# A DLRM tower on one core: the last field rows of the last tile are loaded by SyncE, with four places for ids

## The chip, the core and the metric

The kernel runs on one core of a Trainium2 chip. Its engines work in parallel and meet through semaphores: TensorE (PE, with PEld for its weight loads), VectorE (DVE), ScalarE (ACT), GpSimd (POOL) and SyncE (SP). SP computes nothing; it issues transfers and waits. The metric is the device time of one execution in microseconds (us). A measurement is the median of several executions.

## What is computed

For each of 2048 samples, 26 rows of 128 numbers are taken from 26 tables, and with one dense row they make 27 vectors. The products of every pair of them (351 numbers) and the dense row, twice, go through three layers of weights:

```python
e = jnp.stack([tbl_0[ids[:, 0]], ..., tbl_25[ids[:, 25]]], axis=1)     # 2048 x 26 x 128
combined = jnp.concatenate([dense_output[:, None, :], e], axis=1)      # 27 vectors of 128
interactions = jnp.einsum('bfd,bgd->bfg', combined, combined)
z = concatenate([dense_output, interactions[:, iu, ju]])               # iu < ju: 351 pairs
h = concatenate([z, dense_output])
h = jnp.maximum(h @ W_top1 + b_top1, 0.0)                              # 607 -> 512
h = jnp.maximum(h @ W_top2 + b_top2, 0.0)                              # 512 -> 256
y = h @ W_top3                                                         # 256 -> 1
```

## The kernel before

The 2048 samples are cut into 8 pairs of tiles (`PAIRS`), 256 samples to a pair, 128 to a tile; the tiles of a pair are u = 0 and u = 1. The line numbers are those of the kernel before.

**How rows come in.** Nine or ten of the 26 fields have small tables. They are looked up on PE: DVE makes a one-hot matrix of the sample ids (`make_onehot`, L524), PE multiplies it with the table (`look_up`, L732 and L737), ACT copies the sums into `features` (L655). The other fields are gathered: POOL issues one indirect transfer of 128 rows for each field of each tile (L485) into `rows[u]`, PE transposes the rows (`transpose_rows`, L752) and ACT copies them into `features` (L603). The fields of a tile are gathered in five groups: groups 0 to 3 of four fields, and group 4 of one, field 11 (`EXTRA_FIELD`). In pairs 3 and 4 field 11 is looked up on PE and group 4 falls away. In all there are 268 gathers, in tile order, each waiting until the buffer it writes was transposed one pair earlier.

**Ids for the one-hot matrices.** SP loads them with 38 transfers (`load_ids`, L382), each for one or two lookups, into `ID_PLACES` = 5 places in turn. Load n may be issued when the one-hots of load n - 5 have been made. A pair has four or five such loads (pair 1 has seven, pair 7 two).

**The loop over pairs.** In step s, PE makes the products within the tiles of pair s (`multiply_features`, L780: one for u = 0, one for u = 1, 64 matmuls each into the two banks `g_bank`), and between them the layers of pair s - 1: layer 1 (`layer1_dense`, L799, and `layer1_interactions`, L811), layer 2 (`layer2`, L826, two halves m) and layer 3 (L832). After the second product comes the lookup and transposing work for pair s + 1 (`fill_features`). DVE and ACT copy the products out of the banks into `blocks` (L538 and L615). DVE's order in step s is: the copies for u = 0, the first three one-hot chunks of pair s + 1, two small products for the output of pair s - 1 (L543 and L547), the copies for u = 1, the other chunks of pair s + 1.

**SP in step s** (`step`, L432) stores the output of pair s - 1 (L429), waits for the copies into `blocks`, moves them into the packed layout `z` with nine transfers (L441), loads `dense` (L403) after layer 1 of pair s - 1, loads `dense_feature` (L399) and then the ids of pair s + 2 (L382). SP takes its instructions strictly in order. After the last step it waits for layer 1 of pair 6 (L456), loads `dense` for pair 7, and moves `z` for u = 0 (L460, nine transfers) and, with POOL, for u = 1 (L465, four; L493, five).

**The last pair** has no next pair to prepare. PE runs: transposes of groups 0 and 1 of tile u = 1, the first half of layer 2 of pair 6, transposes of groups 2 and 3, the second half of layer 2, the transpose of group 4, the products of u = 1, layer 3 of pair 6, and then both tiles of pair 7 one after the other through layers 1 to 3 (the loop at L888). ACT copies in the same order; it also applies the activation of layer 2 (`relu2`, L629) between the copies of the transposes.

Of the kernel before, what the change touches and what calls it, by code (L numbers as in the profile page):

```python
# [23 lines left out]
BATCH, FIELDS, D = 2048, 26, 128  # L24
# [136 lines left out]


ID_LOADS = plan_ids()
ID_PLACES = 5

EARLY_LOADS = 2
ID_COLS = 2 * PAIR
# [28 lines left out]
    return NGRP * (2 * s + u) - 2 * extras_before(s) - u * is_extra(s)  # L196


def build(nc, ids_gather, ids_onehot, dense_t, tables, identity,
          w_pairs, w_dense, b1, w2, b2, w3, y_out):  # L200
    f32, f32r, i32, i16 = mybir.dt.float32, mybir.dt.float32r, mybir.dt.int32, mybir.dt.int16
    ALU, ACT = mybir.AluOpType, mybir.ActivationFunctionType
# [1 line left out]
    with ExitStack() as ctx:  # L204
# [33 lines left out]
        hidden2 = sbuf("hidden2", [128, M2, PAIR], f32)  # L238
        y_row = sbuf("y_row", [1, PAIR], f32)
        ones = sbuf("ones", [128, 1], f32)  # L240

        w1ab = hidden1[:, :, :].rearrange("p m c -> p (m c)").rearrange("p (a n) -> p a n", a=2)

# [74 lines left out]
        gathered = [[sem(f"gathered{u}_{g}") for g in range(NGRP)] for u in range(2)]  # L318
        ids_loaded = [sem(f"ids_loaded{i}") for i in range(ID_PLACES)]
        row_idx_made = sem("row_idx_made")  # L320
        row_number_ready = sem("row_number_ready")
        ident_loaded = sem("ident_loaded")
        dense_feature_loaded = sem("dense_feature_loaded")
# [50 lines left out]
        @block.sync  # L374
        def _(sp):
            def load_ids(n):
                if n >= ID_PLACES:
                    s, _, end = ID_LOADS[n - ID_PLACES]
                    sp.wait_ge(onehot_made, chunks_of(s, end - 1)[-1] + 1)
                begin = sum(load_width(m) for m in range(n))  # L380
                place, width = ID_COLS * (n % ID_PLACES), load_width(n)
                sp.dma_start(ids[:, place:place + width], ids_onehot[0:1, begin:begin + width].broadcast_to([128, width])  # L382
                             ).then_inc(ids_loaded[n % ID_PLACES], 16)

            def load_ids_of(s, some=slice(None)):
                for n in [n for n, load in enumerate(ID_LOADS) if load[0] == s][some]:
                    load_ids(n)

            sp.dma_start(index[:, 0:1, :], ids_gather[:, 0:1, :]).then_inc(index_loaded[0], 16)
            load_ids(0)  # L390
            load_ids(1)
            sp.sem_inc(y_stored, 16)

            def load_table(k):
                sp.dma_start(table_raw[k][:, :, :], tables[TABLE_FIELDS[k]].rearrange("(p t) d -> p t d", t=KTS[k])
                             ).then_inc(table_loaded[k], 16)

            def load_dense_feature(pair):
                sp.dma_start(dense_feature[:, :], dense_t[:, bass.ds(pair * PAIR, PAIR)]  # L399
                             ).then_inc(dense_feature_loaded, 16)  # L400

            def load_dense(pair):
                sp.dma_start(dense[:, :], dense_t[:, bass.ds(pair * PAIR, PAIR)]).then_inc(dense_loaded, 16)  # L403

            for k in range(K1H):
                load_table(k)
                if k in (1, 3, 5):
                    load_ids((k + 3) // 2)
                if k == 2:
                    sp.dma_start(index[:, 1:, :], ids_gather[:, 1:, :]).then_inc(index_loaded[1], 16)  # L410
                if k == 3:
                    sp.dma_start(ident[:, :], identity).then_inc(ident_loaded, 16)
                if k == 5:
                    load_dense_feature(0)
            load_table(K1H)
            load_ids_of(1, slice(0, EARLY_LOADS))
            sp.wait_ge(dense_placed, 1)
            load_dense_feature(1)
            sp.dma_start(w1z[0:ZROWS, :, :], w_pairs).then_inc(w1z_loaded, 16)
            sp.dma_start(w1ab, w_dense.rearrange("a p n -> p a n")).then_inc(w1ab_loaded, 16)  # L420
            sp.dma_start(w2s[:, :, :], w2.rearrange("(k p) n -> p k n", p=128)).then_inc(tail_weights_loaded, 16)
            sp.dma_start(w3s[:, :], w3).then_inc(tail_weights_loaded, 16)
            sp.dma_start(b1s[:, :], b1).then_inc(tail_weights_loaded, 16)
            sp.dma_start(b2s[:, :], b2).then_inc(tail_weights_loaded, 16)
            load_ids_of(1, slice(EARLY_LOADS, ID_PLACES))

            def store_y(begin, made):
                sp.wait_ge(y_copied, made)
                sp.dma_start(y_out[bass.ds(begin, PAIR), :].rearrange("(a n) o -> a (n o)", a=1),  # L429
                             y_row[:, :]).then_inc(y_stored, 16)  # L430

            def step(s):  # L432
                if s > 0:
                    store_y((s - 1) * PAIR, s)
                if s == 0:
                    load_ids_of(1, slice(ID_PLACES, None))
                sp.wait_ge(gram_copied[0], 2 * GBANKS * (s + 1))
                sp.wait_ge(gram_copied[1], 2 * GBANKS * (s + 1))
                for c in range(SHIFTS):
                    place, source = packed_rows(c, 0, 2)  # L440
                    sp.dma_start(place, source).then_inc(z_shifted, 16)  # L441
                if s > 0:
                    sp.wait_ge(h1_summed, M1 * s)
                load_dense(s)
                if s + 2 < PAIRS:
                    sp.wait_ge(dense_placed, s + 2)
                    load_dense_feature(s + 2)
                    load_ids_of(s + 2)

            for s in range(PAIRS - 1):  # L450
                step(s)

            last = PAIRS - 1
            sp.wait_ge(gram_copied[0], 2 * GBANKS * last + GBANKS)
            sp.wait_ge(gram_copied[1], 2 * GBANKS * last + GBANKS)
            sp.wait_ge(h1_summed, M1 * last)  # L456
            load_dense(last)
            for c in range(SHIFTS):
                place, source = packed_rows(c, 0, 1)
                sp.dma_start(place, source).then_inc(z_half_shifted[0], 16)  # L460
            sp.wait_ge(gram_copied[0], 2 * GBANKS * PAIRS)
            sp.wait_ge(gram_copied[1], 2 * GBANKS * PAIRS)
            for c in range(SHIFTS - POOL_SHIFTS):
                place, source = packed_rows(c, 1, 2)
                sp.dma_start(place, source).then_inc(z_half_shifted[1], 16)  # L465
            store_y((last - 1) * PAIR, last)
            store_y(last * PAIR, PAIRS + 1)
            sp.wait_ge(y_stored, 16 * (PAIRS + 1))

        @block.gpsimd  # L470
        def _(pool):
# [4 lines left out]
            for tile in range(2 * PAIRS):  # L476
                u = tile % 2
                if tile < 2:
                    pool.wait_ge(index_loaded[tile], 16)
                for g in range(groups(tile // 2)):  # L480
                    if tile >= 2:
                        pair = tile // 2 - 1
                        pool.wait_ge(transposed, groups_before(pair, u) + min(g + 1, groups(pair)))
                    for n in range(GROUP_AT[g], GROUP_AT[g + 1]):
                        pool.indirect_dma_start(  # L485
                            out=rows[u][:, n, :], out_offset=None, in_=tables[GATHER_FIELDS[n]],
                            in_offset=bass.IndirectOffsetOnAxis(ap=index[:, tile, n:n + 1], axis=0)
                        ).then_inc(gathered[u][g], 16)
# [92 lines left out]
        def _(act):  # L581
# [86 lines left out]
            def step(s):  # L668
# [6 lines left out]
                copy_transposes(s, 1, range(2))  # L675
                if not first:
                    relu2(s - 1, range(1))
                late = groups(s) - last
                copy_transposes(s, 1, range(2, late))
                if not first:  # L680
                    relu2(s - 1, range(1, M2))
# [33 lines left out]

        @block.tensor
        def _(pe):
            def look_up(s, i):
                k, pairs = LOOKUPS[s][i]
                sums = lookup_sums(s, i)  # L720
# [20 lines left out]
            def transpose_rows(s, u, some):  # L741
                for g in some:
                    begin, end = GROUP_AT[g], GROUP_AT[g + 1]
                    pairs = s + 1 - extras_before(s) if g == NGRP - 1 else s + 1
                    pe.wait_ge(gathered[u][g], 16 * (end - begin) * pairs)


                    banks = transpose_banks(s, u)
                    if g >= banks:
                        pe.wait_ge(transpose_copied, groups_before(s, u) + g - banks + 1)  # L750
                    for i in range(end - begin):
                        last_mm = pe.transpose(t_bank[g % banks][:, i, :], rows[u][:, begin + i, :], ident[:, :])  # L752
                    last_mm.then_inc(transposed, 1)

            def fill_features(s, begin=0):
# [83 lines left out]
                last_mm.then_inc(y_summed, 1)  # L839

            def step(s):
                first, last = s == 0, s == PAIRS - 1
                if not first:

                    pe.wait_ge(lookup_copied, lookups_before(s) + (lookups(s) - 1) // 2 * 2)
# [7 lines left out]
                if not first:  # L853
                    layer2(s - 1, 0)

                late = groups(s) - last if not first else TBANKS
                transpose_rows(s, 1, range(2, late))
                if not first:
                    layer2(s - 1, 1)
                else:  # L860
                    look_up(1, 0)
                transpose_rows(s, 1, range(late, groups(s)))
                if first:
                    for k in range(1, EARLY):
# [23 lines left out]
            for u in range(2):  # L888
                if u == 1:

                    pe.wait_ge(gram_copied[0], 2 * GBANKS * PAIRS)
                    pe.wait_ge(gram_copied[1], 2 * GBANKS * PAIRS)
                layer1_dense(PAIRS - 1 + u, 0, u)
                layer1_dense(PAIRS - 1 + u, 1, u)
                layer1(PAIRS - 1 + u, range(M1), u)
                if u == 1:
                    pe.wait_ge(y_copied, PAIRS - 1)
# [71 lines left out]
```

## Time and profile before

| | |
|---|---|
| median of 3 runs | 361.93 us (361.67 to 362.15) |
| the profiled execution: its time | 362.05 us |
| its span | 360.2 us |
| PE busy | 345.1 us, 96% of the span |
| POOL busy | 256.8 us, 71% |
| DVE busy | 248.1 us, 69% |
| ACT busy | 178.1 us, 49% |
| granted TensorE clock | full in all 40 slices |

Busy time of PE is modelled from pipelined matmuls, so "96%" means that the matmuls follow each other closely. A POOL gather takes 0.94 us and the next one starts 0.30 us later. SP's transfers are not counted as busy; its rows give the time that SP spends to issue one, and the landing comes later. Between the end of the span and the execution's own time lie 1.85 us.

### The profile page before, as it was taken

Reading aid. Unit: us, or ns where it says so; the run is one execution under the profiler, and the core shown is the slowest. Engines: PE = TensorE matmul, PEld = TensorE weight load, DVE = VectorE, ACT = ScalarE, POOL = GpSimd, SP = SyncE. Lnnn points to the kernel's source line nnn. Section 1 sums busy time; section 2 is a strip of 40 time slices with the busy share of each in tenths; the row PEclk is TensorE's granted clock in tenths of the full one; section 3 lists DMA queues with packets and bytes.
Section 4 is the critical chain, followed back from the end, with each engine's and each line's share of the span. In section 5 each row is a group of like instructions: output and inputs, shape, how many; then the busy total and the mean of one; then the engine's idle time right before and its main releaser. Section 6 shows DMA issues by size and latency. Waiting matters only on the chain.

```text
span 360.2 us, 8581 instructions
## 1 busy us (share of the span) xinstructions
PE 345.1 (96%) x3602; PEld 296.1 (82%) x3602; DVE 248.1 (69%) x256; ACT 178.1 (49%) x355; POOL 256.8 (71%) x279
## 2 busy tenths in 40 slices
PE   6987889999999999999999999999999999999897
PEld 5876788778888788777987888888897888898796
DVE  7999869995669574795757937495857939433130
ACT  2998637234543345333463344543463354554553
POOL 5777777777777777777777777777777777777330
PEclk9999999999999999999999999999999999999999
DMA  5992923422124321343213512153213412141210
GB/s 184 367 345 62 299 82 98 134 76 67 56 79 142 80 60 53 95 128 80 62 53 96 139 56 58 53 133 114 61 53 95 112 51 61 56 109 55 72 25 0
DMA packets 22071, 36.02 MB, mean 100 GB/s; under 512 B 6812, under 2 KB 15186, under 8 KB 22034
## 3 DMA queue, kind: packets, MB, share of 16 engines
q0 software_dynamic: 8736, 17.64, 17.6%
q1 hardware_dynamic: 13298, 17.84, 16.2%
q8 instruction: 28, 0.46, 0.5%
q14 instruction: 9, 0.07, 0.1%
HBM read 32.32 MB, written 0.01 MB: 90 GB/s over the span
## 4 chain that ended last, share of the span: by engine, by line
PE 70%; POOL 11%; issue 10%; DVE 7%; ACT 1%; DMA 1%; DVEq 0%
PE x_bank L732 14%; PE x_bank L737 13%; PE g_bank L780 13%; POOL rows L485 11%; PE x_bank L811 8%; PE t_bank L752 6%; PE x_bank L826 5%; DVE onehot L524 4%; PE x_bank L799 3%; PE x_bank L882 3%; DVE table_lo L513 2%; PE t_bank L826 1%; DVE blocks L538 1%; PE g_bank L811 1%; PE x_bank L832 1%
## 5 line engine op out<-in xcount | busy, mean ns | idle before, releaser
L485 POOL DMA_INDIRECT rows<-tbl,index x268 | 253.5, 946 | 83.2 <-issue 80.5
L524 DVE TENSOR_TENSOR onehot<-ids,row_number 128x2048 fp32r<-128x2048 int16 (+3 forms) x85 | 179.4, 2170 | 14.9 <-PE x_bank L737 13.3
L732 PE MATMUL x_bank<-onehot,table_hi 128*128 128x512 f32 (+1 forms) x370 | 87.4, 364 | 4.8 <-DVE onehot L524 3.2
L737 PE MATMUL x_bank<-onehot,table_lo 128*128 128x512 f32 (+1 forms) x370 | 82.9, 352 | 0.6 <-DVE table_lo L513 0.6
L655 ACT ACTIVATE features<-x_bank 128x512 f32<-128x512 f32 (+1 forms) x43 | 40.1, 933 | 87.0 <-PE x_bank L737 85.9
L538 DVE COPY blocks<-g_bank 26x208 f32<-26x208 f32 x128 | 46.6, 364 | 50.3 <-PE g_bank L780 46.2
L732 PEld LDWEIGHTS x_bank<-onehot,table_hi 128*128 128x128 f32 x370 | 58.5, 189 | 19.8 <-issue 5.3
L737 PEld LDWEIGHTS x_bank<-onehot,table_lo 128*128 128x128 f32 x370 | 61.4, 189 | 10.7 <-DVE table_lo L513 0.8
L780 PEld LDWEIGHTS g_bank<-features 128*58 128x58 f32 x2048 | 57.6, 133 | 9.0 <-issue 4.5
L780 PE MATMUL g_bank<-features 128*58 128x52 f32 x2048 | 61.3, 217 | 2.3 <-ACT features L603 1.5
L615 ACT ACTIVATE blocks<-g_bank 26x208 f32<-26x208 f32 x128 | 43.2, 337 | 24.0 <-PE g_bank L780 21.0
L603 ACT ACTIVATE features<-t_bank 128x512 f32<-128x512 f32 (+1 forms) x76 | 46.7, 649 | 3.3 <-PE t_bank L752 3.2
L811 PE MATMUL x_bank<-z,w1z 128*128 128x256 f32 (+1 forms) x192 | 44.0, 366 | 0.0
L752 PE MATMUL t_bank<-ident,rows 128*128 128x128 f32 x268 | 38.3, 273 | 1.9 <-issue 1.3
L811 PEld LDWEIGHTS x_bank<-z,w1z 128*128 128x128 f32 x192 | 34.9, 190 | 4.3
L752 PEld LDWEIGHTS t_bank<-ident,rows 128*128 128x128 f32 x268 | 31.9, 140 | 7.0 <-issue 1.7
L621 ACT ACTIVATE hidden<-x_bank,b1s 128x256 f32<-128x256 f32 (+1 forms) x32 | 14.7, 460 | 33.6 <-PE x_bank L811 33.6
L826 PE MATMUL x_bank<-hidden,w2s 128*128 128x256 f32 x112 | 26.5, 379 | 0.0
L826 PEld LDWEIGHTS x_bank<-hidden,w2s 128*128 128x128 f32 x112 | 20.2, 190 | 2.2
L799 PE MATMUL x_bank<-dense,w1d 128*128 128x256 f32 (+1 forms) x64 | 19.1, 382 | 0.4 <-issue 0.4
L585 ACT ACTIVATE table_hi<-table_raw 128x1024 fp32r<-128x1024 f32 (+1 forms) x10 | 11.5, 1149 | 6.5 <-DMA table_raw<-tbl 6.5
L547 DVE SCALAR_TENSOR_TENSOR hidden<-hidden,w3s,row_number 128x256 f32<-128x256 f32 x7 | 3.4, 481 | 15.9 <-ACT hidden L629 15.9
(53 smaller groups left out, 129.0 us busy)
## 6 DMA issues: line engine op xcount, KB each, us to landing
ids<-ids_onehot SPq DMA_DIRECT2D x36, 128.0 KB, 2.9
rows<-tbl,index POOLq DMA_INDIRECT x268, 3.0
table_raw<-tbl SPq DMA_DIRECT2D x6, 512.0 KB, 11.4
table_raw<-tbl SPq DMA_DIRECT2D x4, 640.0 KB, 11.1
dense_feature<-dense_t SPq DMA_DIRECT2D x8, 128.0 KB, 2.8
dense<-dense_t SPq DMA_DIRECT2D x8, 128.0 KB, 2.4
w1z<-w_pairs SPq DMA_DIRECT2D x1, 768.0 KB, 5.8
z<-blocks SPq DMA_DIRECT2D x7, 78.0 KB
```

Source lines behind the costliest of these rows:

```text
L485: pool.indirect_dma_start(out=rows[u][:, n, :], out_offset=None, in_=tables[GATHER_FIELDS[n]], in_offset=bass.IndirectOffsetOnAxis(ap=inde ...
L524: dve.tensor_tensor(onehot[c % ONEHOT_SLOTS][0:KROWS, 0:blocks_made * width].rearrange("p (t c) -> p t c", c=width), ids[0:KROWS, col:end_ ...
L538: last_copy = dve.tensor_copy(place, source)
L603: act.activation(features[:, u, :, to + begin:to + end], bank[:, 0:end - begin, :].rearrange("d f p -> d p f"), ACT.Copy).then_inc(transpo ...
L615: last_copy = act.activation(place, source, ACT.Copy)
L655: act.activation(slots[:, at:at + SHIFT * len(pairs) - SHIFT + 1:SHIFT, :], lookup_sums(s, i).rearrange("d (h c) -> d h c", c=PAIR), ACT.C ...
L732: pe.matmul(sums, table_hi[k][0:KROWS, kt, :], onehot_block(c, kt), start=kt == 0, stop=False)
L737: last_mm = pe.matmul(sums, table_lo[k][0:KROWS, kt, :], onehot_block(c, kt), start=False, stop=kt + 1 == KTS[k])
L752: last_mm = pe.transpose(t_bank[g % banks][:, i, :], rows[u][:, begin + i, :], ident[:, :])
L780: last_mm = pe.matmul(g_bank[i % 2][HALF_ROWS * h:HALF_ROWS * h + GRAM_ROWS, GRAM_COLS * t:GRAM_COLS * (t + 1)], features[:, u, p:p + JH, ...
L811: last_mm = pe.matmul(h1_sum(m, u), w1z[0:ZROWS, r, 128 * m:128 * (m + 1)], z[0:ZROWS, r, begin:end, :, :], start=False, stop=r == RTILES - 1)
L826: last_mm = pe.matmul(bank[m][:, 0:width], w2s[:, k, 128 * m:128 * (m + 1)], hidden1[:, k, 0:width], start=k == 0, stop=k == M1 - 1)
```

## The change

The field-11 rows of the last tile (pair 7, u = 1, group 4) no longer come from GpSimd. SP loads them: for each of the 128 samples it reads one id from SBUF into a register (`value_load`), and issues one transfer of a 512-byte row from the table address in that register into one partition of a new tile `sync_rows`. It does 19 rows in each of steps 0 to 5 and 14 in step 6, after `dense_feature` and ahead of the ids of pair s + 2. PE's wait for that group is on these 128 transfers. The ids come with one new small load. `ID_PLACES` is 4 in place of 5. In the last pair the order is changed: the transposes of group 3 go behind the second half of layer 2, and the first two dense matmuls of pair 7, u = 0, are taken from the final loop and stand between the transposes of groups 3 and 4, behind a wait for the activation of layer 2.

```diff
-ID_PLACES = 5
+ID_PLACES = 4
...
+        sync_rows = sbuf("sync_rows", [128, D], f32)
+        sync_ids = sbuf("sync_ids", [1, TILE], i32)
...
+            sp.dma_start(sync_ids[:, :], ids_sync).then_inc(sync_ids_loaded, 16)
             load_ids_of(1, slice(EARLY_LOADS, ID_PLACES))
...
+            def load_rows(begin, end):
+                for p in range(begin, end):
+                    row = sp.value_load(sync_ids[0:1, p:p + 1], min_val=0, max_val=TABLE_ROWS[K1H] - 1)
+                    sp.dma_start(sync_rows[p:p + 1, :], tables[EXTRA_FIELD][bass.ds(row, 1), :]
+                                 ).then_inc(sync_rows_loaded, 16)
...
                     load_dense_feature(s + 2)
+                if s == 0:
+                    sp.wait_ge(sync_ids_loaded, 16)
+                share = -(-TILE // (PAIRS - 1))
+                load_rows(min(share * s, TILE), min(share * (s + 1), TILE))
+                if s + 2 < PAIRS:
                     load_ids_of(s + 2)
...
-                for g in range(groups(tile // 2)):
+                for g in range(groups(tile // 2) - (tile == 2 * PAIRS - 1)):
...
-                late = groups(s) - last
+                late = groups(s) - 2 * last
                 copy_transposes(s, 1, range(2, late))
...
+                    by_sync = (s, u, g) == (last_pair, 1, NGRP - 1)
+                    if by_sync:
+                        pe.wait_ge(sync_rows_loaded, 16 * TILE)
...
+                        source = sync_rows[:, :] if by_sync else rows[u][:, begin + i, :]
...
+                if last:
+                    transpose_rows(s, 1, range(late, groups(s) - 1))
+                    pe.wait_ge(h2_ready, M2 * last_pair)
+                    layer1_dense(last_pair, 0, 0)
+                    layer1_dense(last_pair, 1, 0)
+                    late = groups(s) - 1
                 transpose_rows(s, 1, range(late, groups(s)))
...
-                layer1_dense(PAIRS - 1 + u, 0, u)
-                layer1_dense(PAIRS - 1 + u, 1, u)
+                if u == 1:
+                    layer1_dense(PAIRS - 1 + u, 0, u)
+                    layer1_dense(PAIRS - 1 + u, 1, u)
```

On SP, in a step of the middle, before: the end of the step and the start of the next. `z`, `dense` and `dense_feature` are named above; `y` is the output.

```order
L441 DMA z<-blocks 2x512
L403 DMA dense<-dense_t 128x256
L399 DMA dense_feature<-dense_t 128x256
L382 DMA ids<-ids_onehot 128x512 x5
L429 DMA y<-y_row 1x256
L441 DMA z<-blocks 26x768
```

Now, at the same place; a TENSOR_LOAD is the read of one id, an ISA an instruction on registers, and of the 19 rows the first two are shown.

```order
L453 DMA z<-blocks 2x512
L408 DMA dense<-dense_t 128x256
L404 DMA dense_feature<-dense_t 128x256
L440 TENSOR_LOAD sync_ids
L440 ISA x2
L441 ISA
L441 DMA sync_rows<-tbl 1x128
L440 TENSOR_LOAD sync_ids
L440 ISA x2
L441 ISA
L441 DMA sync_rows<-tbl 1x128
```

In front of the ids stand now 19 times five instructions.

On PE in the last pair, before, from the transposes of groups 0 and 1 of tile u = 1 to layer 1 of pair 7:

```order
L752 MATMUL t_bank<-ident,rows 128x128 x8
L826 MATMUL x_bank<-hidden,w2s 128x256 x4
L752 MATMUL t_bank<-ident,rows 128x128 x8
L826 MATMUL x_bank<-hidden,w2s 128x256 x4
L752 MATMUL t_bank<-ident,rows 128x128
L780 MATMUL g_bank<-features 58x52 x64
L832 MATMUL t_bank<-hidden,ones 1x256
L799 MATMUL x_bank<-dense,w1d 128x128 x2
L811 MATMUL x_bank<-z,w1z 128x128 x6
```

Now:

```order
L777 MATMUL t_bank<-ident,rows 128x128 x8
L851 MATMUL x_bank<-hidden,w2s 128x256 x4
L777 MATMUL t_bank<-ident,rows 128x128 x4
L851 MATMUL x_bank<-hidden,w2s 128x256 x4
L777 MATMUL t_bank<-ident,rows 128x128 x4
L824 MATMUL x_bank<-dense,w1d 128x128 x2
L777 MATMUL t_bank<-ident,sync_rows 128x128
L805 MATMUL g_bank<-features 58x52 x64
L857 MATMUL t_bank<-hidden,ones 1x256
L836 MATMUL x_bank<-z,w1z 128x128 x6
```

Four transposes have gone behind layer 2, two dense matmuls have come ahead of the last transpose, and layer 1 starts without them. ACT's copies follow: the copy of group 3 stands now behind the second activation of layer 2.

## Rows read from the trace of the kernel before

**Rows 1.** The page: the chain of work that ended last, shares of the span.

```profile
PE 70%; POOL 11%; issue 10%; DVE 7%; ACT 1%; DMA 1%; DVEq 0%
```

**Rows 2.** Time line of POOL's last gathers: start, us, engine, instruction [idle before <-releaser].

```profile
335.52 0.94 POOL L485 DMA_INDIRECT rows<-tbl,index  x1 [0.30 <-issue]
336.76 0.94 POOL L485 DMA_INDIRECT rows<-tbl,index  x1 [0.30 <-issue]
```

**Rows 3.** Time line of PE at the end of the last pair.

```profile
337.07 0.60 PE L752 MATMUL t_bank<-ident,rows 128*128 128x128 f32 x4
338.15 0.66 PE L752 MATMUL t_bank<-ident,rows 128*128 128x128 f32 x4 [0.48 <-DMA rows<-tbl,index]
338.64 1.89 PE L826 MATMUL x_bank<-hidden,w2s 128*128 128x256 f32 x8
340.37 0.27 PE L752 MATMUL t_bank<-ident,rows 128*128 128x128 f32 x1
341.37 3.85 PE L780 MATMUL g_bank<-features 128*58 128x52 f32 x128 [0.73 <-ACT features L603]
...
345.68 0.71 PE L799 MATMUL x_bank<-dense,w1d 128*128 128x128 f32 x4
346.23 1.50 PE L811 MATMUL x_bank<-z,w1z 128*128 128x128 f32 x12
...
351.69 1.50 PE L811 MATMUL g_bank<-z,w1z 128*128 128x128 f32 x12
```

**Rows 4.** Time line of ACT in the same stretch.

```profile
338.84 0.73 ACT L603 ACTIVATE features<-t_bank 128x512 f32<-128x512 f32 x1 [0.41 <-PE t_bank L752]
340.57 0.47 ACT L629 ACTIVATE hidden<-x_bank,b2s 128x256 f32<-128x256 f32 x1 [1.00 <-PE x_bank L826]
340.94 0.38 ACT L603 ACTIVATE features<-t_bank 128x128 f32<-128x128 f32 x1
```

**Rows 5.** Line L493, POOL's moves of z for u = 1: durations (ns), starts, landing.

```profile
L493 POOL DMA_DIRECT2D z<-blocks x5: 577/589/623, 346.7 to 349.0; - x5
...
DMA to landing us min/median/max: 1.8/1.9/2.0
```

**Rows 6.** Time line of SP in step 4, and the next step's first transfer.

```profile
240.18 0.43 SPq L399 DMA_DIRECT2D dense_feature<-dense_t  x1
240.66 8.03 SPq L382 DMA_DIRECT2D ids<-ids_onehot  x5
271.49 0.27 SPq L429 DMA_DIRECT2D y<-y_row  x1
```

**Rows 7.** Time line of DVE in step 5, which uses those ids.

```profile
256.68 6.68 DVE L524 TENSOR_TENSOR onehot<-ids,row_number 128x2048 fp32r<-128x2048 int16 x3
264.39 0.49 DVE L543 TENSOR_SCALAR row_number<-hidden,w3s 128x256 f32<-128x256 f32 x1 [1.03 <-ACT hidden L629]
267.11 0.48 DVE L547 SCALAR_TENSOR_TENSOR hidden<-hidden,w3s,row_number 128x256 f32<-128x256 f32 x1 [2.22 <-ACT hidden L629]
267.60 1.59 DVE L538 COPY blocks<-g_bank 26x208 f32<-26x208 f32 x4
```

**Rows 8.** The page: transfers of ids, size of one, median us to landing.

```profile
ids<-ids_onehot SPq DMA_DIRECT2D x36, 128.0 KB, 2.9
```

**Rows 9.** Time line of SP's start; ahead of its second row stands a semaphore instruction (L392).

```profile
1.20 0.88 SPq L382 DMA_DIRECT2D ids<-ids_onehot  x2
2.20 0.83 SPq L395 DMA_DIRECT2D table_raw<-tbl  x2
...
7.90 0.76 SPq L382 DMA_DIRECT2D ids<-ids_onehot  x1
```

**Rows 10.** Time line of SP at the end of step 6, to the last `dense`.

```profile
320.91 14.14 SPq L403 DMA_DIRECT2D dense<-dense_t  x2
```

**Rows 11.** Time line of DVE: its first one-hots, and those after the copies of step 0.

```profile
4.48 7.22 DVE L524 TENSOR_TENSOR onehot<-ids,row_number 128x2560 fp32r<-128x2560 int16 x3 [1.37 <-DMA ids<-ids_onehot]
...
55.73 4.49 DVE L524 TENSOR_TENSOR onehot<-ids,row_number 128x2048 fp32r<-128x2048 int16 x2
```

More of the change, by code:

```diff
@@ L196, in groups_before, with build @@
     return NGRP * (2 * s + u) - 2 * extras_before(s) - u * is_extra(s)
-def build(nc, ids_gather, ids_onehot, dense_t, tables, identity,
+def build(nc, ids_gather, ids_onehot, ids_sync, dense_t, tables, identity,
           w_pairs, w_dense, b1, w2, b2, w3, y_out):
@@ L320, in build @@
         row_idx_made = sem("row_idx_made")
+        sync_ids_loaded = sem("sync_ids_loaded")
+        sync_rows_loaded = sem("sync_rows_loaded")
         row_number_ready = sem("row_number_ready")
@@ L717, in _ @@
         def _(pe):
+            last_pair = PAIRS - 1
             def look_up(s, i):
@@ L744, in transpose_rows @@
                     pairs = s + 1 - extras_before(s) if g == NGRP - 1 else s + 1
-                    pe.wait_ge(gathered[u][g], 16 * (end - begin) * pairs)
+                    by_sync = (s, u, g) == (last_pair, 1, NGRP - 1)
+                    if by_sync:
+                        pe.wait_ge(sync_rows_loaded, 16 * TILE)
+                    else:
+                        pe.wait_ge(gathered[u][g], 16 * (end - begin) * pairs)
                     banks = transpose_banks(s, u)
@@ L751, in transpose_rows @@
                     for i in range(end - begin):
-                        last_mm = pe.transpose(t_bank[g % banks][:, i, :], rows[u][:, begin + i, :], ident[:, :])
+                        source = sync_rows[:, :] if by_sync else rows[u][:, begin + i, :]
+                        last_mm = pe.transpose(t_bank[g % banks][:, i, :], source, ident[:, :])
                     last_mm.then_inc(transposed, 1)
@@ L841, in step @@
             def step(s):
-                first, last = s == 0, s == PAIRS - 1
+                first, last = s == 0, s == last_pair
                 if not first:
@@ L854, in step @@
                     layer2(s - 1, 0)
-                late = groups(s) - last if not first else TBANKS
+                late = groups(s) - 2 * last if not first else TBANKS
                 transpose_rows(s, 1, range(2, late))
@@ L943 @@
         "ids_onehot": np.concatenate(loads)[None, :],
+        "ids_sync": by_tile[-1, -1, :, :, EXTRA_FIELD].reshape(1, TILE),
         "dense_t": np.asarray(inputs["r_dense_output"]).T,
@@ L964 @@
     y = nc.dram_tensor("y", (BATCH, 1), mybir.dt.float32, kind="ExternalOutput").ap()
-    build(nc, ap["ids_gather"], ap["ids_onehot"], ap["dense_t"], [ap[f"tbl_{f}"] for f in range(FIELDS)],
+    build(nc, ap["ids_gather"], ap["ids_onehot"], ap["ids_sync"], ap["dense_t"], [ap[f"tbl_{f}"] for f in range(FIELDS)],
           ap["identity"], ap["w_pairs"], ap["w_dense"], ap["b1"], ap["w2"],
```

## The prediction, made before the changed kernel was run

> **What bounds the kernel now.** I read the page first. PE's matmuls fill 96% of the span, and the chain that ended last runs 70% on PE, 11% on POOL and 10% on "issue", which is the gap between two POOL gathers [rows 1]. So there are two streams with little slack: PE's, and POOL's 268 gathers, one every 336.76 - 335.52 = 1.24 us to the end [rows 2]. Then I read the time line of the last pair, where the change says it acts. PE waits there twice. It stands 0.48 us before the transposes of group 3, for POOL's rows, and 0.73 us before the products of tile u = 1, for ACT's copies [rows 3]. The first wait is for the gather issued at 335.52, which lands about 338.1 (2.6 us later). The last gather, which the change removes, is issued at 336.76 and by the same 2.6 us lands at 339.4; PE transposes its rows at 340.37, behind layer 2, with no wait. **Nobody waits for the gather that is removed.** What the change can win must come from the order of the last pair, and what it can lose from SP.
>
> **The order of the last pair.** I lay PE's and ACT's work out again with the durations of [rows 3, 4].
> - Group 2's transposes start at 337.07 as before. In the old order matmuls follow a group of four transposes by 338.64 - 338.15 = 0.49 us, so layer 2's second half starts at 337.55, and the next transposes 340.37 - 338.64 = 1.73 us later, at 339.28. Group 3 landed at 338.1, so the 0.48 us wait is gone. These transposes end at 339.9.
> - Layer 2's second half ends at 339.44 (1.89 us). ACT's activation starts 0.04 us later, as it does at 340.57, and ends at 339.95. ACT then copies group 3, 339.95 to 340.6 (0.73 us, of which some 0.1 overlaps, as between 340.57 and 340.94).
> - PE waits for that activation, some 0.25 us, and at 340.0 starts the two dense matmuls. Layer 1 follows two such by 346.23 - 345.68 = 0.55 us, so the transpose of the SP rows starts at about 340.5 and ends at 340.77. ACT's copy of it (0.38 us) runs from 340.8 to 341.18, and the products start 0.05 us later as now, at about 341.2 in place of 341.37: **0.17 us** won. The products themselves are unchanged.
> - Layer 1 of pair 7 then starts without the two dense matmuls: **0.55 us** won. They lie in PE's wait for ACT's copy; without that cover they would cost the 0.55 again.
> - What is late next: `z` for u = 1 leaves `blocks` only 0.17 us earlier. Its last POOL move is issued at 349.0 and lands by 351.0 at the latest [rows 5], so now by 350.85. PE asked for it at 351.69 [rows 3] and will ask at 350.97. It still lands in time, by 0.1 us.
>
> Sum: 0.72 us at the end of the last pair. Had the gather stayed, this order could have the same.
>
> **SP's row loads.** The trace has no read of a register from SBUF and no transfer from a register's address, so I bound X, SP's time for one row (five instructions). A one-row transfer, the output's, takes 0.27 us to issue [rows 6]. Between two transfers SP loses 0.05 us (240.18 + 0.43 to 240.66) [rows 6]; with one semaphore instruction between it is 2.20 - 2.08 = 0.12 [rows 9], so a plain SP instruction costs 0.07. Transfer, two gaps and three register instructions make 0.27 + 0.10 + 0.21 = 0.58, and the read comes on top. If the read is a plain instruction X is 0.6. If it takes as long as the longest issue here, a gather's 0.94 [rows 2], X is 1.52. I take the read at 0.27, as SP's shortest instruction that goes to memory: **X = 0.85**.
>
> The 19 rows of a step stand ahead of the ids that DVE needs in the next step. In step 4 ids could be issued from 240.66 [rows 6], and land 2.9 us after issue [rows 8]. DVE starts on them at 256.68; behind its three chunks it idles 1.03 and 2.22 us, waiting for ACT [rows 7]. So ids may come as late as 256.68 + 3.25 = 259.93 before the copies at 267.60 move, for which PE's products wait. That leaves (259.93 - 2.9 - 240.66) / 19 = **0.86 us per row**. Step 4 is the tightest of six; read in the same way, step 5 allows 0.99 and the other four 1.06 to 1.13. With X = 0.85 all six fit, the tightest by 0.2 us: cost 0. Beyond that every step that is late gives its whole excess to PE, 19 times (X minus its bound). In step 6 there are 14 rows in the 14.14 us that hold two transfers of `dense` of 0.4 each [rows 10]: 13.3 / 14 = 0.95 us per row before the last `dense` moves. The row transfers themselves are 512 bytes each and hidden; the last must have landed by 340.5.
>
> **Four places.** Load n now waits for the one-hots of load n - 4. Load 4, issued at 7.90 in the middle of the table loads [rows 9], waits for DVE's first chunk, the first third of 7.22 us from 4.48, so made by 6.9 to 7.3 [rows 11]: no wait. The last load of pair 1 stands ahead of the first move of `z` and now waits for the two chunks that end at 55.73 + 4.49 = 60.22 [rows 11] in place of the first of them; SP's step 0 moves by 2 us, counted in its bound above. The fifth load of a pair now waits for the one-hots of the pair's first lookup, in step 5 at about 261; SP has nothing to do before 271.49 [rows 6, 7]. Cost 0.
>
> **The sum.** The profiled execution took 362.05 us (span 360.2 and 1.85 around it). Minus 0.72 gives 361.33; the median lies 0.12 below that execution, so I forecast **361.2 us**. The 0.2% that a measurement of this kernel can tell is 0.72 us, that is 361.21 and 362.65: the forecast lies on the line.
>
> **The rivals.**
> 1. *Ids a little late.* The read is a bus access that costs as much as issuing a transfer of 128 rows, 0.43 us [rows 6]; X = 1.01. Step 4 is late by 19 x 0.15 = 2.8 us and step 5 by 0.4: 361.2 + 3.2 = 364.4. The point from which it decides is 0.86; up to X = 0.95 it stays within the 0.2%. For it: my X lies 0.01 below the bound. Against it: SP's other instructions are short.
> 2. *SP becomes the bound.* At X = 1.2, between rival 1 and the upper end, all six steps are late: 2.2, 2.4, 1.3, 2.7, 6.4 and 4.0 us, in sum 19, and step 6's 3.4 us, half of it hidden: about 382. Each 0.1 us of X above that adds 11 us. For it: the upper end of X is far away. Against it: SP has 22.8 us with nothing to do between its last ids in step 4 and the next step [rows 6].
>  The Trainium skill's page "DMA: Bandwidth & Descriptors", in "Latency and other measured facts", gives a read into a register a floor of about 600 ns; by that X would be 1.18 and the sum, an estimate, some 379. Its page "Runtime: NRT & Kernel Launch", in "Instruction fetch mechanics", has about 200 ns per register; by that X would be 0.78 and the forecast would stand. No row here shows either.
> 3. *The last pair gives less.* The dense matmuls stand ahead of the last transpose; if they take 0.17 us longer, or `z` for u = 1 lands 0.2 late, 0.2 to 0.7 us of the gain is gone: 361.4 to 361.9, no change.
>
> **How the numbers follow.** Chances: the forecast's case 0.48 (361.2, own range 360.8 to 361.6), rival 1 0.27 (361.4 to 366), rival 2 0.18 (above 366), rival 3 0.07. The forecast's case is split evenly by the line at 361.21: faster 0.24. Within 0.2%: the other 0.24, rival 3 with 0.07, and 0.09 of rival 1, in sum 0.40. Slower: 0.18 of rival 1 and rival 2's 0.18, in sum 0.36. The range begins at 360.8, goes up through rival 1 and ends at 368, X about 1.08; rival 2 is left out.
>
> **What would show it.** SP's rows in step 4: 19 row loads from about 240.7, the ids issued at about 256.8. X is read there at once. DVE's one-hots of step 5 then wait about 3 us for ids, which the trace names as a transfer; the copies behind L547 stay in place. If I am wrong about X, DVE's wait for ids is longer than 3.3 us in some step and PE's products of u = 1 wait for DVE's copies. In the last pair PE should no longer wait for gathered rows, should wait some 0.25 us for the activation ahead of the dense matmuls, and layer 1 of pair 7 should follow layer 3 of pair 6 directly. A wait of PE for `sync_rows`, or for `z` at u = 1, would speak against the sum.

## The result: 10% slower, and the profile after

| | before | after |
|---|---|---|
| time, median of 6 runs each | 361.94 us (361.67 to 362.43) | 398.6 us (397.24 to 400.8) |
| ratio | | 1.1014 (1.099 to 1.1038) |
| profiled execution, its span | 362.05, 360.2 us | 397.45, 395.6 us |
| PE's matmuls, share of the span | 96% | 89% |
| chain that ended last | PE 70%, POOL 11% [rows 1] | SP's queue 48%, issue 16%, DVE 15%, PE 12% |

The forecast was 361.2 us with a range to 368. The result lies 30 us above that range.

The page of the changed kernel comes first: the busy time of the engines, the chain by engine and by line, and two groups (the last figures of a group are the idle time ahead of it and what ended most of that).

```profile
PE 352.0 (89%) x3602; PEld 301.4 (76%) x3602; DVE 247.0 (62%) x256; ACT 178.1 (45%) x355; POOL 256.1 (65%) x278
...
SPq 48%; issue 16%; DVE 15%; PE 12%; DMA 6%; ACT 1%; DVEq 0%
SPq L440 22%; SPq L453 12%; SPq L441 11%; DVE onehot L542 10%; PE g_bank L805 6%; DMA ids<-ids_onehot 6%; DVE table_lo L531 3%; SPq L478 2%; DVE blocks L556 1%; PE t_bank L851 1%; SPq L408 1%; PE x_bank L752 1%; PE x_bank L836 1%; PE x_bank L757 1%; DVE hidden L565 1%
...
L542 DVE TENSOR_TENSOR onehot<-ids,row_number 128x2048 fp32r<-128x2048 int16 (+3 forms) x85 | 179.4, 2169 | 65.8 <-DMA ids<-ids_onehot 50.4
...
L805 PE MATMUL g_bank<-features 128*58 128x52 f32 x2048 | 66.1, 225 | 28.7 <-DVE blocks L556 26.8
```

The chain now runs through SP: L440 is the read of an id into a register, L441 the row transfer. From there it goes through the landing of `ids` to DVE's one-hots, and only then to PE. DVE waits 50.4 us for ids, where before only its first one-hots did, 1.37 us [rows 11], and PE's products wait 26.8 us for DVE's copies, where before they waited for none.

SP's time line in steps 4 and 6, to be read beside [rows 6, 10]:

```profile
256.74 0.43 SPq L404 DMA_DIRECT2D dense_feature<-dense_t  x1
258.15 23.19 SPq L441 DMA_DIRECT2D sync_rows<-tbl  x19
281.38 8.06 SPq L387 DMA_DIRECT2D ids<-ids_onehot  x5
297.58 0.27 SPq L435 DMA_DIRECT2D y<-y_row  x1
...
346.76 0.27 SPq L435 DMA_DIRECT2D y<-y_row  x1
...
354.10 0.40 SPq L408 DMA_DIRECT2D dense<-dense_t  x1
355.50 16.87 SPq L441 DMA_DIRECT2D sync_rows<-tbl  x14
372.48 0.38 SPq L408 DMA_DIRECT2D dense<-dense_t  x1
372.92 7.54 SPq L478 DMA_DIRECT2D z<-blocks  x9
```

Nineteen row transfers take 23.19 us, of which the last is 0.26: **one row costs (23.19 - 0.26) / 18 = 1.27 us of SP**, not 0.85. The ids of step 5 are issued 24.64 us after `dense_feature`, where before it was 0.48. What a row consists of stands in the view of line L440 and in that of L441: instruction, its count, duration in ns (least, median, longest), first and last start.

```profile
L440 SPq TENSOR_LOAD <-sync_ids x128: 440/490/669, 68.8 to 371.2; - x128
L440 SPq FUSED_REGOPS  x128: 152/152/187, 69.3 to 371.7; - x128
L440 SPq SEQ_ASSERT  x128: 18/18/37, 69.6 to 371.9; - x128
```

```profile
L441 SPq FUSED_REGOPS  x128: 37/37/48, 69.7 to 372.0; - x128
L441 SPq MOVE sync_rows<-tbl x128: 37/38/43, 69.8 to 372.0; - x128
L441 SPq DMA_DIRECT2D sync_rows<-tbl x128: 254/255/310, 69.8 to 372.1; - x128
```

These six sum to 0.99 us; the remaining 0.28 is six gaps of about 0.05, as between SP's transfers in [rows 6]. The register read alone is 0.49. The Trainium skill, page "DMA: Bandwidth & Descriptors", section "Latency and other measured facts", has a floor of about 600 ns for it: the trace is below that, at 490 in the median and 440 at the least. The Trainium skill's page "Runtime: NRT & Kernel Launch", section "Instruction fetch mechanics", has about 200 ns per register, for loads of registers that the runtime puts in; a read of an id from SBUF costs more than twice that here.

On DVE the one-hots of step 5, which started at 256.68 without a wait [rows 7], now wait 11.08 us; the time line has six such waits (7.07, 8.00, 5.84, 8.36, 11.08 and 8.10), one for each step that loads rows ahead of ids. The fifth:

```profile
284.61 6.68 DVE L542 TENSOR_TENSOR onehot<-ids,row_number 128x2048 fp32r<-128x2048 int16 x3 [11.08 <-DMA ids<-ids_onehot]
```

Part of each wait eats the time that DVE idled for ACT (1.03 and 2.22 us in [rows 7]); the rest reaches PE. PE's time line shows it at the products of u = 1: six waits of 3.69, 3.55, 2.56, 4.02, 7.69 and 5.25 us. The second and the sixth with the lookups behind them, the fifth, and then the last pair:

```profile
151.62 1.92 PE L805 MATMUL g_bank<-features 128*58 128x52 f32 x64 [3.55 <-DVE blocks L556]
...
153.99 1.19 PE L752 MATMUL x_bank<-onehot,table_hi 128*128 128x512 f32 x4
...
292.98 3.44 PE L805 MATMUL g_bank<-features 128*58 128x52 f32 x64 [7.69 <-DVE blocks L556]
...
341.93 3.45 PE L805 MATMUL g_bank<-features 128*58 128x52 f32 x64 [5.25 <-DVE blocks L556]
...
346.25 2.10 PE L752 MATMUL x_bank<-onehot,table_hi 128*128 128x256 f32 x10
...
374.90 0.68 PE L824 MATMUL x_bank<-dense,w1d 128*128 128x128 f32 x4 [1.11 <-DMA dense<-dense_t]
...
381.55 1.60 PE L836 MATMUL x_bank<-z,w1z 128*128 128x128 f32 x12 [1.00 <-DMA z<-blocks]
```

The same 64 products take 1.92 us after the second wait and 3.45 after the sixth. The view by stretches gives the reason: its columns are the stretch and its length, the busy time of PE, PE's weight loads, DVE, ACT and POOL, the granted clock (1.00 is full speed), and the DMA share.

```profile
341.00:342.50 1.50, 0.57 (x12) 0.57 (x14) 1.44 (x5) 0.00 (x0) 1.10 (x2) 0.50 0.15 44
342.50:347.00 4.50, 4.50 (x63) 3.54 (x62) 1.61 (x5) 1.72 (x5) 3.37 (x4) 0.50 0.21 57
...
151.40:156.00 4.60, 4.38 (x75) 3.55 (x76) 2.35 (x7) 1.73 (x5) 3.38 (x5) 1.00 0.34 82
```

After the wait of 5.25 us TensorE ran at 0.50, the 1.2 GHz level; after that of 3.55 it stayed at 1.00, 2.4 GHz. From the start of the products to the first lookup matmul it is 153.99 - 151.62 = 2.37 us after the second wait. After four of the six waits (3.69, 4.02, 7.69, 5.25) the same stretch is 1.18, 1.40, 1.60 and 1.95 longer: 6.1 us. Some of the lookups behind it are slower too: the page has PE busy for 352.0 us, in the kernel before for 345.1, with 3602 matmuls in both, so that all of the slow clock is worth about 6.9 us.

**The account of the 35.4 us of span.** PE's six waits 26.8, the slow clock behind four of them 6.1, the last pair 48.89 - 46.66 = 2.2 (from the store of y before it, SP's row at 346.76 here and 313.58 before, to the end of the span). The sum is 35.1; with 6.9 for the clock it is 35.9, and a difference of that size stays unexplained. This is the account of the profiled execution, 397.45 us. The six executions go from 397.24 to 400.8, and the two with the lowest mean clock (0.966 and 0.961, the others 0.970 to 0.974) are the two longest, 400.8 and 400.69.

### The profile page after: what moved, and what is told of

It reads as the page before. It is cut to its first block, busy times and chain, and to the rows that moved or that the text cites. A ratio compares the mean times of both kernels' runs of the same rounds, so it can differ in the third digit from the quotient of the medians.

```text
span 395.6 us, 9352 instructions
## 1 busy us (share of the span) xinstructions
PE 352.0 (89%) x3602; PEld 301.4 (76%) x3602; DVE 247.0 (62%) x256; ACT 178.1 (45%) x355; POOL 256.1 (65%) x278
## 4 chain that ended last, share of the span: by engine, by line
SPq 48%; issue 16%; DVE 15%; PE 12%; DMA 6%; ACT 1%; DVEq 0%
SPq L440 22%; SPq L453 12%; SPq L441 11%; DVE onehot L542 10%; PE g_bank L805 6%; DMA ids<-ids_onehot 6%; DVE table_lo L531 3%; SPq L478 2%; DVE blocks L556 1%; PE t_bank L851 1%; SPq L408 1%; PE x_bank L752 1%; PE x_bank L836 1%; PE x_bank L757 1%; DVE hidden L565 1%
## 5 line engine op out<-in xcount | busy, mean ns | idle before, releaser
L542 DVE TENSOR_TENSOR onehot<-ids,row_number 128x2048 fp32r<-128x2048 int16 (+3 forms) x85 | 179.4, 2169 | 65.8 <-DMA ids<-ids_onehot 50.4
L752 PE MATMUL x_bank<-onehot,table_hi 128*128 128x512 f32 (+1 forms) x370 | 88.3, 367 | 5.1 <-DVE onehot L542 3.5
L805 PE MATMUL g_bank<-features 128*58 128x52 f32 x2048 | 66.1, 225 | 28.7 <-DVE blocks L556 26.8
L805 PEld LDWEIGHTS g_bank<-features 128*58 128x58 f32 x2048 | 62.1, 141 | 35.4 <-DVE blocks L556 28.8
L752 PEld LDWEIGHTS x_bank<-onehot,table_hi 128*128 128x128 f32 x370 | 59.5, 193 | 21.3 <-issue 5.8
L511 POOL DMA_DIRECT2D z<-blocks x5 | 2.9, 596 | 31.6 <-DVE blocks L556 31.6
```

Source lines behind the costliest of these rows:

```text
L542: dve.tensor_tensor(onehot[c % ONEHOT_SLOTS][0:KROWS, 0:blocks_made * width].rearrange("p (t c) -> p t c", c=width), ids[0:KROWS, col:end_ ...
L752: pe.matmul(sums, table_hi[k][0:KROWS, kt, :], onehot_block(c, kt), start=kt == 0, stop=False)
L805: last_mm = pe.matmul(g_bank[i % 2][HALF_ROWS * h:HALF_ROWS * h + GRAM_ROWS, GRAM_COLS * t:GRAM_COLS * (t + 1)], features[:, u, p:p + JH, ...
```

## The experiments

**One part of the change at a time.** Three kernels are the kernel before with one edit each: the new order of the last pair with the gather kept and five places; the last gather left out (PE then transposes for field 11 of the last tile the rows of the pair before, so this kernel leaves those features out); and four places. The kernel before was timed again beside the experiments, with 362.11 us for the first four and 362.26 us for the others.

```diff
@@ order_only
-                late = groups(s) - last
+                late = groups(s) - 2 * last
...
-                late = groups(s) - last if not first else TBANKS
+                late = groups(s) - 2 * last if not first else TBANKS
...
+                if last:
+                    transpose_rows(s, 1, range(late, groups(s) - 1))
+                    pe.wait_ge(h2_ready, M2 * (PAIRS - 1))
+                    layer1_dense(PAIRS - 1, 0, 0)
+                    layer1_dense(PAIRS - 1, 1, 0)
+                    late = groups(s) - 1
...
-                layer1_dense(PAIRS - 1 + u, 0, u)
-                layer1_dense(PAIRS - 1 + u, 1, u)
+                if u == 1:
+                    layer1_dense(PAIRS - 1 + u, 0, u)
+                    layer1_dense(PAIRS - 1 + u, 1, u)
@@ no_last_gather
-                for g in range(groups(tile // 2)):
+                for g in range(groups(tile // 2) - (tile == 2 * PAIRS - 1)):
...
-                    pe.wait_ge(gathered[u][g], 16 * (end - begin) * pairs)
+                    pe.wait_ge(gathered[u][g], 16 * (end - begin) * (pairs - ((s, u, g) == (PAIRS - 1, 1, NGRP - 1))))
@@ places4
-ID_PLACES = 5
+ID_PLACES = 4
```

> The kernel before with the new order of the last pair and nothing else: GpSimd keeps all 268 gathers, ids keep five places. Theory (the order is what wins, the row loads are what loses): PE no longer waits 0.48 us before the transposes of group 3, layer 1 of pair 7 starts without its two dense matmuls, about 0.72 us less than before: 361.2 us. Rival (the order wins only because group 4's rows lie there early): PE waits for the last gather and the time stays at 361.9 us.

> The kernel before without POOL's last gather; the field-11 features of the last tile are then those of the tile of pair 6, everything else is computed. Theory (nobody waits for that gather): no change, 361.9 us. Rival (POOL's stream bounds the end): one gather of 1.25 us less, 360.7 us.

> The kernel before with four places for ids and nothing else. Theory: SP waits for one-hots somewhat earlier in its order, but no id lands later than DVE needs it: 361.9 us, no change. Rival (with four places the ids themselves come late): DVE waits for ids in each step, several us more, 365 us or above.

| kernel | median, us (before: 362.11) | ratio | span | last pair, from y to the end |
|---|---|---|---|---|
| before | 362.11 | | 360.2 | 46.66 |
| order_only | 362.04 | 0.999 (0.998 to 1.0001) | 360.4 | 46.07 |
| no_last_gather | 362.0 | 0.9995 (0.9982 to 1.0007) | 360.1 | 46.02 |
| places4 | 362.24 | 1.0001 (0.9988 to 1.0013) | 360.4 | 46.10 |

(The row of before has the span of the profiled execution shown ahead.) None can be told from the kernel before. That nobody waits for the last gather, and that four places cost nothing, is borne out. The order is more interesting. PE's time line in the last pair of order_only:

```profile
337.76 0.60 PE L752 MATMUL t_bank<-ident,rows 128*128 128x128 f32 x4
338.19 1.89 PE L826 MATMUL x_bank<-hidden,w2s 128*128 128x256 f32 x8
...
340.65 0.71 PE L799 MATMUL x_bank<-dense,w1d 128*128 128x128 f32 x4
...
341.95 3.86 PE L780 MATMUL g_bank<-features 128*58 128x52 f32 x128 [0.47 <-ACT features L603]
...
346.26 1.60 PE L811 MATMUL x_bank<-z,w1z 128*128 128x128 f32 x12
```

and of places4, in the old order:

```profile
337.90 1.04 PE L752 MATMUL t_bank<-ident,rows 128*128 128x128 f32 x8
338.77 1.89 PE L826 MATMUL x_bank<-hidden,w2s 128*128 128x256 f32 x8
...
341.50 3.85 PE L780 MATMUL g_bank<-features 128*58 128x52 f32 x128 [0.73 <-ACT features L603]
```

In order_only the steps of the prediction are there: no wait for rows, and layer 1 follows its products after 346.26 - 341.95 = 4.31 us, in place of 346.23 - 341.37 = 4.86 [rows 3]: 0.55 won. From the last store of y to the products it is 27.66 us (before 27.79): 0.13 won. The twelve matmuls of layer 1 take 0.10 longer (1.60 for 1.50). In sum 0.59 against the profiled execution of before. But the old order in places4 has no wait for rows either: its groups 2 and 3 run as one, eight transposes, and its products come 27.23 us after the last y (314.27). PE started the run later there: its first lookup matmul begins at 12.53, in before at 11.75, and POOL's last gather for group 3 goes out at 335.18, in before at 335.52 [rows 2]. no_last_gather, also in the old order, has no wait for rows either. So the 0.48 us of [rows 3] is no fixed cost. It is what PE is ahead of POOL in that one execution; in the two others it is not there, and their end is the same. Against such an execution the new order wins 0.55 behind the products and loses 27.66 - 27.23 = 0.43 ahead of them, and 0.10 in layer 1: nothing.

**Does the place of the rows or their price make the loss?** One kernel is the changed one with the first four ids loads of a step ahead of the rows. If PE, POOL or the DMA queues suffered from the rows as such, this would not help.

```diff
@@ ids_first (after)
+                if s + 2 < PAIRS:
+                    load_ids_of(s + 2, slice(0, 4))
                 load_rows(min(share * s, TILE), min(share * (s + 1), TILE))
                 if s + 2 < PAIRS:
-                    load_ids_of(s + 2)
+                    load_ids_of(s + 2, slice(4, None))
```

> The changed kernel with the rows of a step behind the first four loads of ids instead of ahead of them (the fifth load follows the rows). Theory (SP's row loads take 1.27 us each and make the ids behind them late): DVE's waits for ids in steps 1 to 6 (48 us in the changed kernel) go to zero, and only step 6 stays late, whose 14 rows hold up the last dense load by some 4.6 us and PE by about 3: 364 us. Rival (128 one-row transfers in the queue, or four places, slow all transfers of ids): DVE still waits and the time stays above 385 us.

Measured: 364.79 us against 362.11, ratio 1.0068 (1.0046 to 1.009). SP in steps 4 and 6:

```profile
242.08 7.07 SPq L387 DMA_DIRECT2D ids<-ids_onehot  x4
250.16 23.12 SPq L441 DMA_DIRECT2D sync_rows<-tbl  x19
...
322.81 16.94 SPq L441 DMA_DIRECT2D sync_rows<-tbl  x14
339.87 0.37 SPq L408 DMA_DIRECT2D dense<-dense_t  x1
```

The rows cost what they did, 23.12 us a step, and all but 2.7 of the 36.7 us of loss are gone: **the rows themselves hurt nobody; their place ahead of the ids does.** DVE's waits for ids are back to one of 1.6 us at the start. What is left is the last pair, 48.95 us, by the waits view:

```profile
PE x_bank L826 <- DMA dense<-dense_t: 2.0, 1, 2.0
...
PE x_bank L838 <- DMA z<-blocks: 1.0, 1, 1.0
```

**Nothing in step 6.** The same kernel with 22 rows in each of steps 0 to 4, the other 18 in step 5 and none in step 6.

```diff
@@ ids_first_six (ids_first)
-                share = -(-TILE // (PAIRS - 1))
+                share = -(-TILE // (PAIRS - 2))
```

> The changed kernel with the rows behind the first four loads of ids and all 128 rows in steps 0 to 5 (22 a step), none in step 6. Theory: no step is late and the last dense load goes out on time; what is left is the new order of the last pair, worth 0.4 to 0.6 us: 361.4 us, the same as the kernel with the new order alone. Rival (128 row transfers cost something in themselves): 363 us or above.

Measured: 362.14 us against 362.26, ratio 0.9993 (0.9981 to 1.0005), last pair 46.13 us, as in order_only. So the 14 rows of step 6 cost 48.95 - 46.13 = 2.8 us, and rows loaded in time cost nothing at 1.27 us each. With everything hidden the kernel is where it was before: the change, its new order of the last pair included, wins nothing that these runs can tell.

**A cheaper row.** The changed kernel without the range check of the id.

```diff
@@ no_check (after)
-                    row = sp.value_load(sync_ids[0:1, p:p + 1], min_val=0, max_val=TABLE_ROWS[K1H] - 1)
+                    row = sp.value_load(sync_ids[0:1, p:p + 1])
+                    row = nc.s_assert_within(row, 0, TABLE_ROWS[K1H] - 1, skip_runtime_bounds_check_because="ids lie within the table")
```

> The changed kernel without the range check of each id: two of SP's instructions per row fall away, a row should take 1.27 - 0.27 = 1.00 us (in the changed kernel 1.27). Theory (a step is late by 19 times what a row takes above its bound, 0.86 in step 4, 0.99 in step 5, above 1.06 in the others): PE waits for DVE's copies 2.6 us in the step that uses step 4's ids, 0.2 in the next and not at all in the other four; minus the 0.6 of the last pair, 364.1 us. Rival (the loss goes with the number of row transfers, which is the same): 390 us or above.

Measured: 365.06 us against 362.26, ratio 1.0089 (1.0055 to 1.0124). SP's step 4, in its time line:

```profile
240.80 18.21 SPq L442 DMA_DIRECT2D sync_rows<-tbl  x19
259.06 7.89 SPq L387 DMA_DIRECT2D ids<-ids_onehot  x5
```

and PE's products of step 5:

```profile
270.48 1.92 PE L806 MATMUL g_bank<-features 128*58 128x52 f32 x64 [2.62 <-DVE blocks L557]
```

A row is now (18.21 - 0.26) / 18 = 1.00 us: the check's two instructions and their gaps were 0.27. PE's waits for DVE's copies fall from 26.8 to 3.0 us, two in number, 2.62 and 0.4. That is the test of the bounds: 19 x (1.00 - 0.86) = 2.7 for the tightest step, 19 x (1.00 - 0.99) = 0.2 for the next, nothing for the other four. The median is 1 us above what was expected. The span is 362.4, 2.2 over before, as the waits make it; some 0.8 of the profiled execution's 365.06 lies outside the span beyond the 1.85 us that before has there. In the other four executions it is 1.77 to 1.89 outside, but two of them have longer spans, 364.7 and 366.0; why is open.

**The old order in the changed kernel.** Everything of the change but the order of the last pair; one execution, 402.25 us.

```diff
@@ old_order (after)
-                late = groups(s) - 2 * last
+                late = groups(s) - last
...
-                late = groups(s) - 2 * last if not first else TBANKS
+                late = groups(s) - last if not first else TBANKS
...
-                if last:
-                    transpose_rows(s, 1, range(late, groups(s) - 1))
-                    pe.wait_ge(h2_ready, M2 * last_pair)
-                    layer1_dense(last_pair, 0, 0)
-                    layer1_dense(last_pair, 1, 0)
-                    late = groups(s) - 1
...
-                if u == 1:
-                    layer1_dense(PAIRS - 1 + u, 0, u)
-                    layer1_dense(PAIRS - 1 + u, 1, u)
+                layer1_dense(PAIRS - 1 + u, 0, u)
+                layer1_dense(PAIRS - 1 + u, 1, u)
```

> The changed kernel with the old order of the last pair; SP still loads the rows. Theory: there the last pair hangs on SP (the last dense load and z for u = 0 are late by some 4.6 us), so the order makes nothing: from the last-but-one output store of the steps to the end as long as in the changed kernel, within 0.5 us. Rival (the order is worth its 0.6 us there too): 0.6 us longer.

The last pair takes 50.49 us in place of 48.89. PE's time line:

```profile
381.66 0.71 PE L824 MATMUL x_bank<-dense,w1d 128*128 128x128 f32 x4
384.71 1.66 PE L836 MATMUL x_bank<-z,w1z 128*128 128x128 f32 x12 [2.34 <-DMA z<-blocks]
...
386.69 1.49 PE L836 MATMUL x_bank<-z,w1z 128*128 128x128 f32 x6
...
389.62 2.00 PE L851 MATMUL t_bank<-hidden,w2s 128*128 128x128 f32 x16
```

and two stretches of it:

```profile
382.00:385.00 3.00, 0.66 (x6) 0.47 (x5) 0.00 (x0) 0.33 (x1) 2.35 (x5) 1.00 0.14 26
...
386.50:389.60 3.10, 3.10 (x16) 3.10 (x16) 0.00 (x0) 0.64 (x2) 0.00 (x0) 0.51 0.09 20
```

Layer 1 starts when `z` has landed: 384.71 - 349.96 = 34.75 us after the last y, in the changed kernel 381.55 - 346.76 = 34.79. So with rows in step 6 the order moves the start of layer 1 not at all; PE only waits 2.34 us there in place of 1.00. What differs comes behind it: from 384.71 to layer 2 at 389.62 it is 4.91 us, in the changed kernel 3.3 (381.55 to 384.83), and the granted clock is 0.51. The 1.6 us go with that clock, in this one execution. The rest of its longer span (400.4 against 395.6) lies ahead of the last pair, 349.96 - 346.76 = 3.2 us, where the clock fell behind five of PE's six waits in place of four.

**Another place for the dense matmuls.** order_only with the two dense matmuls behind the last transposes, so that they don't delay the products.

```diff
@@ order_dense_late (order_only)
+                transpose_rows(s, 1, range(late, groups(s)))
                 if last:
-                    transpose_rows(s, 1, range(late, groups(s) - 1))
...
-                    late = groups(s) - 1
-                transpose_rows(s, 1, range(late, groups(s)))
```

> The kernel before with the new order of the last pair, but with the two dense matmuls behind the transpose of group 4 instead of ahead of it; GpSimd keeps all gathers. Theory: the last transpose no longer waits for the activation of layer 2, ACT copies group 4 straight after group 3, the products start 0.4 us earlier than before and layer 1 another 0.55: some 0.8 us less than before, 361.1 us, and 0.2 to 0.3 less than the order alone. Rival (z for u = 1 then ends the wait): no better than the order alone, 361.5 us.

Measured: 361.77 us against 362.26, ratio 0.9988 (0.9972 to 1.0003); last pair 45.85. Its products stand 340.60 - 313.17 = 27.43 us after the last y, between those of places4 and of order_only. This is the lowest median of the eight, but the interval still holds 1. The spans of the same executions say more for it: their median is 359.6 us against 360.35, so 0.75 less, near the 0.8 that was expected. What lies outside the span is larger in this kernel, 2.06 us in the median against 1.84, and why is open. By the metric no version here clearly beats the kernel before.

## Why the prediction was wrong, point by point

- **"X = 0.85" failed.** One row costs SP 1.27 us. The read is 0.49, not 0.27. The rest is 0.78, not 0.58: I counted three register instructions of 0.07 with their gaps, and the trace has four, of which the check's first alone takes 0.15. Of the miss of 0.42 the read is 0.22, the others 0.20. The working put the read at "SP's shortest instruction that goes to memory", a transfer's issue; that row was no neighbour of a read that has to bring a value back. The value lies within the bound, 0.6 to 1.52; the range reached only to X = 1.08, and what lies above was counted as rival 2 at 0.18.
- **"Step 4 is the tightest", "0.86 us per row", and the rule beyond it held.** With 1.27 the prediction's own terms give PE's waits: rival 2's six excesses at 1.2 and 19 x 0.07 = 1.33 more for each are 3.5, 3.7, 2.6, 4.0, 7.7 and 5.3; PE waited 3.69, 3.55, 2.56, 4.02, 7.69 and 5.25. no_check at 1.00 and ids_first, with the ids ahead, say the same.
- **Rival 2 was what happened**, SP as the bound, but its price of 382 at X = 1.2 is short even when X is set right: 361.33 + 26.8 of waits is 388.1, with half of step 6's 4.5 us it is some 390, and the profiled execution took 397.45. One term was missing and one was too small.
- **Missing: the slow clock behind the waits**, 6.1 us up to the first lookups, about 6.9 in all. The prediction counted a wait at its own length.
- **Mis-sized: step 6**, "0.95 us per row before the last `dense` moves", half of the excess hidden. Behind that `dense` stand the nine moves of `z`, 7.5 us of SP, and layer 1 started 381.55 - 372.92 = 8.6 us after the first of them (old_order: 384.71 - 376.12 = 8.6). So `z` ends last there, later than `dense` itself. With 1.27 the 14 rows are 14 x 0.32 = 4.5 us late and cost 2.8. 388.1 + 6.1 + 2.8 = 397.0, against the 397.45 measured. That it comes so close is in part luck: with the clock's 6.9 it is 397.8.
- **"Nobody waits for the gather that is removed" held** (no_last_gather, ratio 0.9995), as did **"Four places. Cost 0"** (places4, 1.0001).
- **The last pair's 0.72 us is mostly not there.** Against the profiled execution it is 0.59, with 0.13 ahead of the products for 0.17, 0.55 behind them, and 0.10 lost in layer 1. In the medians it is 0.07, since the wait of 0.48 us that the new order removes is itself gone in executions in which PE starts later. In the changed kernel it can't be seen at all: PE waits for `dense` and `z` there. A wait for `sync_rows`, the other sign that the prediction named, stands only in old_order, 0.36 us. The PE wait for `z` that the prediction named as speaking against the sum was at u = 1; it came at u = 0.
- **My expectations missed too**: old_order's last pair was put too short, since neither the equal landing of `z` nor the clock was in it; no_check came out 1 us above. order_only, ids_first, ids_first_six and order_dense_late came out 0.7 to 0.8 us above theirs; each had counted a gain of the new order that the medians don't show.

Not tried: several ids to one read, and the ids of the next pair on another queue than SP's.

## What to carry to other kernels

A transfer from a register's address costs its engine the read and the address arithmetic as well, here 1.27 us for a 512-byte row whose issue is 0.26; so such a loop goes behind every load that someone waits for, and each transfer behind it on the queue, to the end of the kernel, gets its own latest time. Where a price is unknown and the bound leaves 1% of room, count the outcome by the far end as well: here every 0.1 us per row beyond the bounds was worth 11 us of waits (114 rows), and the clock's fall came on top. A wait that appears in one profiled execution between two nearly equal streams can be their difference in that execution alone, as the 0.48 us here, and its removal is then worth less than it shows.

## What the runs showed of the hardware

- **The granted clock after a wait of PE.** In the changed kernel it is 0.50 behind the wait of 5.25 us, and behind those of 3.69, 4.02 and 7.69 the products are as slow (2.68, 2.90 and 3.44 us for 1.92); behind waits of 3.55 and 2.56 it stayed at 1.00. In old_order it fell to about 0.5 behind waits of 3.95, 3.79, 4.24, 7.24 and 5.19, not behind one of 1.78, and was 0.51 after one of 2.34; in no_check it stayed at 1.00 behind one of 2.62. In the changed kernel one such fall cost 1.2 to 1.95 us up to the next lookup. Why not behind 2.56, 2.62 and 3.55 the runs don't tell.
- **A register read** from SBUF by SP takes 0.49 us (128 of them, 0.44 to 0.67), and the check of its range 0.27 with the gaps, as much as the issue of the transfer itself.
